# Last stage of an attention and gating layer: the enhanced unit of the last quarter moved to the end and computed row-major, with a new order of work on all engines

## The edit

The last quarter's enhanced unit becomes unit 7, behind all gate units. Its second product is made row-major: the activations are the stationary side, one bank for each strip of 128 rows, and `fused` of that quarter (gate part plus `base`) is added in the same bank by a product with the identity, in place of `back`. `base`, the sum of `hs` and the bias `fe2_b`, is made on ScalarE, where `enhanced` was made on VectorE. The last quarter's moments and inverse roots go strip by strip; strip 6 is normalised on ScalarE and strip 7 on VectorE. The lists of steps of all five engines are new, from the start of the stage. Shown are the parts with new steps, and the new lists' beginnings and ends.

```diff
-    ENHANCED, GATE = (0, 1, 4, 5), (2, 3, 6, 7)
+    ENHANCED, GATE = (0, 2, 4, 7), (1, 3, 5, 6)
...
+    ROW_ORDER = (0, 1)
...
-            if s < LAST * QS:
+            if s < STRIPS - 1:
                 sp.wait_ge(sem["o_out"], s + 1)
             else:
-                sp.wait_ge(sem["o_last"], s - LAST * QS + 1)
+                sp.wait_ge(sem["o_last"], 1)
...
+        def strip_std(i, s):
+
+            s0 = LAST * QS + s
+            pool.wait_ge(sem[f"ve{i}"], LAST + s + 1)
+            nc.gpsimd.tensor_tensor(sd[:, i, s0:s0 + 1], sd[:, i, s0:s0 + 1], keep["minus_half"][:, 0:1], ALU.pow).then_inc(sem[f"rstd{i}"], 1)
...
-        row_std(1, 2), row_std(0, 3), row_std(1, 3)
...
+        row_std(1, 2), strip_std(0, 0), strip_std(0, 1), strip_std(1, 0), strip_std(1, 1)
...
+        def row_product(s, ks):
+
+            n, u, rows = "fe2_w", ENHANCED[LAST], slice(s * P, (s + 1) * P)
+            if ks[0] == 0:
+                bank(pe, ("row", s), "f_g", LAST * QS + s + 1)
+            out = made("row", s)[:, 0:F]
+            for k in ks:
+                pe.wait_ge(sem["v_lo"], u * 2 + k // 2 + 1)
+                nc.tensor.matmul(out, v_hi[:, u % SLOTS, k, rows], hi[n][:, k], start=(k == 0), stop=False)
+                nc.tensor.matmul(out, v_hi[:, u % SLOTS, k, rows], lo[n][:, k], start=False, stop=False)
+                nc.tensor.matmul(out, v_lo[:, u % SLOTS, k, rows], hi[n][:, k], start=False, stop=False)
+
+        def row_add(s, b):
+
+            pe.wait_ge(sem["fused"], LAST * FK + b + 1)
+            last = nc.tensor.matmul(made("row", s)[:, b * P:(b + 1) * P], tg[:, LAST, b, s * P:(s + 1) * P], ident[:, :], start=False, stop=(b == FK - 1))
+            if b == FK - 1:
+                last.then_inc(sem["f_turned"], 1)
+
+        first(0, 0), turn(0), first(0, 1), turn(1), project(0), turn(2), project(1), first(1, 0), first(1, 1), first(2, 0), flip(0, 0, (0,)), flip(0, 0, (1,))
...
+        second(6, 0, (0, 1)), second(6, 0, (2, 3)), back(2, 0), back(2, 1), second(6, 1), row_product(1, (0, 1)), row_product(0, (0, 1))
+        row_product(0, (2, 3)), row_product(1, (2, 3)), row_add(0, 0), row_add(1, 0), row_add(0, 1), row_add(1, 1)
...
+        def base(b):
+            nc.scalar.activation(he[:, b, cols(LAST)], hs[:, b, cols(LAST)], ACT.Identity, bias=column("fe2_b", b)).then_inc(sem["xsum_base"], 1)
...
+        v_high(6, 1), normalise(7, 0), gate(2, 0), normalise(7, 1), gate(2, 1), silu(7, 0), silu(7, 1), v_high(7, 0), gate(3, 0), silu(7, 2)
+        silu(7, 3), v_high(7, 1), gate(3, 1), out_norm(2), out_norm(3), out_norm(4), out_norm(5), out_norm(6)
...
+        def strip_moments(i, s):
+
+            s0 = LAST * QS + s
+            dve.wait_ge(sem[f"bn{i}"], s0 + 1)
+            nc.vector.bn_aggr(mv[:, i, s0], bn[:, i, s0]).then_inc(sem[f"mv{i}"], 1)
+            dve.wait_ge(sem[f"mv{i}"], s0 + 1)
+            nc.vector.tensor_scalar(sd[:, i, s0:s0 + 1], mv[:, i, s0, 1:2], EPS, None, ALU.add).then_inc(sem[f"ve{i}"], 1)
...
+            return made("back", q)[:, s * F:(s + 1) * F] if q < LAST else made("row", s)[:, 0:F]
...
+        def strip_shift():
+
+            s0 = LAST * QS
+            dve.wait_ge(sem["rstd1"], LAST + 1)
+            stt(out=nm[:, s0:s0 + 1], in0=mv[:, 1, s0, 0:1], scalar=-1.0, in1=sd[:, 1, s0:s0 + 1], op0=ALU.mult, op1=ALU.mult).then_inc(sem["nm"], 1)
...
+        fused_stats(2, 0), fused_stats(2, 1), gated(3, 0), moments(0, 2), v_low(7, 1), fused(3, 0), fused_scaled(2, 0), gated(3, 1), fused(3, 1)
+        fused_scaled(2, 1), residual(2, 0), residual(2, 1), residual_stats(2, 0), residual_stats(2, 1), moments(1, 2), fused_stats(3, 0)
+        strip_moments(0, 0), fused_stats(3, 1), fused_scaled(3, 0), strip_moments(0, 1), shift(2), residual(3, 0), fused_scaled(3, 1)
+        residual_stats(3, 0), residual(3, 1), strip_moments(1, 0), residual_stats(3, 1), strip_moments(1, 1), strip_shift(), last_norm(1)
```

More of the change, by code:

```diff
@@ L1082, in row_std @@
             nc.gpsimd.tensor_tensor(sd[:, i, s0:s0 + QS], sd[:, i, s0:s0 + QS], keep["minus_half"][:, 0:QS], ALU.pow).then_inc(sem[f"rstd{i}"], 1)
+        def strip_std(i, s):
+            s0 = LAST * QS + s
+            pool.wait_ge(sem[f"ve{i}"], LAST + s + 1)
+            nc.gpsimd.tensor_tensor(sd[:, i, s0:s0 + 1], sd[:, i, s0:s0 + 1], keep["minus_half"][:, 0:1], ALU.pow).then_inc(sem[f"rstd{i}"], 1)
         pool.wait_ge(sem["in_own"], 48)
         pool.wait_ge(sem["tile_mm"], TILES - 1)
-        own_row(0), inverse_std(0), own_row(1), inverse_std(1), own_row(2), own_row(3), inverse_std(2), inverse_std(3), inverse_std(4), own_row(4), own_row(5)
-        inverse_std(5), own_row(6), own_row(7), row_std(0, 0), row_std(1, 0), inverse_std(6), inverse_std(7), row_std(0, 1), row_std(1, 1), row_std(0, 2)
-        row_std(1, 2), row_std(0, 3), row_std(1, 3)
+        inverse_std(0), own_row(0), own_row(1), own_row(2), own_row(3), inverse_std(1), own_row(4), inverse_std(2), inverse_std(3), own_row(5), own_row(6)
+        own_row(7), inverse_std(4), row_std(0, 0), row_std(1, 0), inverse_std(5), inverse_std(6), row_std(0, 1), inverse_std(7), row_std(1, 1), row_std(0, 2)
+        row_std(1, 2), strip_std(0, 0), strip_std(0, 1), strip_std(1, 0), strip_std(1, 1)
     def tensor(pe):
@@ L1157, in back @@
                 last.then_inc(sem["f_turned"], 1)
-        first(0, 0), turn(0), first(0, 1), first(1, 0), turn(1), project(0), turn(2), first(1, 1), project(1), first(2, 0), first(2, 1), first(3, 0)
-        flip(0, 0, (0,)), flip(0, 0, (1,)), flip(0, 1, (0, 1)), first(3, 1), first(4, 0), first(4, 1), flip(1, 0, (0,)), flip(1, 0, (1,)), flip(1, 1, (0, 1))
-        turn(3), first(5, 0), second(0, 0, (0, 1)), flip(2, 0, (0,)), first(5, 1), flip(2, 0, (1,)), second(0, 0, (2, 3)), flip(2, 1, (0, 1)), project(2)
@@ L1162, in tensor @@
[L1162 to L1165, removed]
@@ L1166, in tensor @@
-        second(4, 1), second(5, 0, (0, 1)), second(5, 0, (2, 3)), flip(7, 0, (0,)), flip(7, 0, (1,)), flip(7, 1, (0, 1)), second(5, 1), second(6, 0, (0, 1))
-        second(6, 0, (2, 3)), second(6, 1), second(7, 0, (0, 1)), second(7, 0, (2, 3)), back(2, 0), back(2, 1), second(7, 1), back(3, 0), back(3, 1)
+        def row_product(s, ks):
[8 more added lines that the diff above has]
+                nc.tensor.matmul(out, v_lo[:, u % SLOTS, k, rows], hi[n][:, k], start=False, stop=False)
@@ new lines, in row_add @@
+        def row_add(s, b):
[4 more added lines that the diff above has]
+        first(0, 0), turn(0), first(0, 1), turn(1), project(0), turn(2), project(1), first(1, 0), first(1, 1), first(2, 0), flip(0, 0, (0,)), flip(0, 0, (1,))
+        flip(0, 1, (0, 1)), first(2, 1), first(3, 0), first(3, 1), flip(1, 0, (0,)), first(4, 0), flip(1, 0, (1,)), flip(1, 1, (0, 1)), turn(3)
@@ new lines, in tensor @@
+        second(0, 0, (0, 1)), first(4, 1), second(0, 0, (2, 3)), second(0, 1), second(1, 0, (0, 1)), project(2), second(1, 0, (2, 3)), second(1, 1)
+        first(5, 0), back(0, 0), back(0, 1), flip(2, 0, (0,)), flip(2, 0, (1,)), flip(2, 1, (0, 1)), project(3), first(5, 1), flip(3, 0, (0,))
+        flip(3, 0, (1,)), flip(3, 1, (0, 1)), flip(4, 0, (0,)), flip(4, 0, (1,)), flip(4, 1, (0, 1)), first(6, 0), first(6, 1), first(7, 0)
+        second(2, 0, (0, 1)), flip(5, 0, (0,)), flip(5, 0, (1,)), flip(5, 1, (0, 1)), second(2, 0, (2, 3)), second(2, 1), second(3, 0, (0, 1))
@@ new lines, in tensor @@
+        second(3, 0, (2, 3)), second(3, 1), first(7, 1), back(1, 0), flip(6, 0, (0,)), flip(6, 0, (1,)), back(1, 1), flip(6, 1, (0, 1)), second(4, 0, (0, 1))
+        second(4, 0, (2, 3)), second(4, 1), second(5, 0, (0, 1)), second(5, 0, (2, 3)), second(5, 1), flip(7, 0, (0,)), flip(7, 0, (1,)), flip(7, 1, (0, 1))
+        second(6, 0, (0, 1)), second(6, 0, (2, 3)), back(2, 0), back(2, 1), second(6, 1), row_product(1, (0, 1)), row_product(0, (0, 1))
+        row_product(0, (2, 3)), row_product(1, (2, 3)), row_add(0, 0), row_add(1, 0), row_add(0, 1), row_add(1, 1)
@@ L1169, in scalar @@
     def scalar(act):
         def x_sum(k):
-            nc.scalar.copy(keep["xsum"][:, k * P:(k + 1) * P], ps[:, k, COLS - P:COLS]).then_inc(sem["xsum"], 1)
+            nc.scalar.copy(keep["xsum"][:, k * P:(k + 1) * P], ps[:, k, COLS - P:COLS]).then_inc(sem["xsum_base"], 1)
         def row(s):
@@ L1216, in scalar @@
         act.wait_ge(sem["strip"], FK)
[L1217 to L1224, removed]
@@ L1225, in scalar @@
-        gate(3, 0), out_norm(3), gate(3, 1), out_norm(4), out_norm(5)
+        x_sum(0), x_sum(1), row(0), row(1), row(2), a_high(0), row(3), row(4), row(5), a_high(1), ha_high(0), a_high(2), row(6), ha_high(1), normalise(0, 0)
+        normalise(0, 1), silu(0, 0), silu(0, 1), v_high(0, 0), row(7), normalise(1, 0), silu(0, 2), silu(0, 3), v_high(0, 1), normalise(1, 1), silu(1, 0)
+        a_high(3), silu(1, 1), v_high(1, 0), silu(1, 2), silu(1, 3), v_high(1, 1), normalise(2, 0), normalise(2, 1), ha_high(2), gate(0, 0), gate(0, 1)
@@ new lines, in scalar @@
```

(51 more changed lines are left out.)

## What the kernel has to compute

```python
Wh = x @ W
h_attn = softmax(where(adj > 0, leaky(e), -9e15)) @ Wh
h_enh = silu(_ln(Wh @ fe1_w + fe1_b) * fe_ln_g + fe_ln_b) @ fe2_w + fe2_b
hs = ...                                   # a state-space part, made earlier
comb = concatenate([h_attn, hs], axis=1)
g = sigmoid(silu(_ln(comb @ g1_w + g1_b) * g_ln_g + g_ln_b) @ g2_w + g2_b)
fused = g * h_attn + (1.0 - g) * hs + h_enh
out = _layernorm(x + (_ln(fused) * ln_g + ln_b))
```

## Where the time went without the edit

| | before |
|---|---|
| median of 3 runs | 342.37 us (342.07 to 344.08) |
| the profiled execution, its own time | 342.06 us |
| its span on the slowest core, core 2 | 340.0 us |
| spans of the cores | 336.9 to 340.0 us |
| TensorE (PE) busy in the span | 325.6 us, 96% |
| VectorE (DVE) | 300.6 us, 88% |
| ScalarE (ACT) | 225.8 us, 66% |
| GpSimd (POOL) | 18.0 us, 5% |

### One profiled run, no edit

One profiled execution on the slowest core, in us unless ns is written; L12 is line 12 of the kernel. 1 busy time (PEld: TensorE's weight loads), 2 busy tenths in 40 slices (PEclk: granted clock), 3 DMA queues, 4 the chain that ended last, 5 costly groups with the idle time before them and its releaser, 6 DMA issues.

```text
span 340.0 us, 6405 instructions; the slowest of 8 cores (336.9 to 340.0 us)
## 1 busy us (share of the span) xinstructions
PE 325.6 (96%) x2277; PEld 297.9 (88%) x2277; DVE 300.6 (88%) x555; ACT 225.8 (66%) x411; POOL 18.0 (5%) x32
## 2 busy tenths in 40 slices
PE   7998999999999999999999999999999999999970
PEld 6873887479999999999999999999998889998960
DVE  2379899689999999999999999999949779898986
ACT  4468645276667878877778787778734367859741
POOL 0000000000000000000000000000000221401112
PEclk9999989999999999999999999999999999999995
DMA  7997699976779999998999999991200000000001
GB/s 173 308 336 253 214 292 296 309 275 181 278 244 310 293 334 310 343 309 252 310 328 334 327 329 324 331 342 42 64 4 3 0 2 0 2 1 31 2 31 62
DMA packets 25509, 69.54 MB, mean 205 GB/s; under 512 B 2178, under 2 KB 15234, under 8 KB 21380
## 3 DMA queue, kind: packets, MB, share of 16 engines
q1 hardware_dynamic: 25476, 69.12, 63.4%
HBM read 68.05 MB, written 1.06 MB: 203 GB/s over the span
## 4 chain that ended last, share of the span: by engine, by line
PE 91%; ACT 2%; DVE 2%; issue 1%; DMA 1%; POOL 0%; POOLq 0%; DVEq 0%; SPq 0%
PE ps L794 18%; PE ps L791 18%; PE ps L790 18%; PE ps L407 4%; PE ps L1121 3%; PE ps L1122 3%; PE ps L1123 3%; PE ps L129 3%; PE ps L131 3%; PE ps L130 3%; PE ps L1145 2%; PE ps L1144 2%; PE ps L1146 2%; PE ps L1133 2%; DMA early_xt_raw<-xt_own 1%
## 5 line engine op out<-in xcount | busy, mean ns | idle before, releaser
L790 PE MATMUL ps<-ring_g_hi,ring_w_hi 128*128 128x258 f32 x504 | 124.0, 283 | 0.0
L791 PE MATMUL ps<-ring_g_lo,ring_w_hi 128*128 128x258 f32 x504 | 123.6, 282 | 0.0
L791 PEld LDWEIGHTS ps<-ring_g_lo,ring_w_hi 128*128 128x128 f32 x504 | 95.5, 190 | 0.2 <-issue 0.2
L790 PEld LDWEIGHTS ps<-ring_g_hi,ring_w_hi 128*128 128x128 f32 x504 | 95.2, 189 | 0.4 <-issue 0.4
L832 ACT ACTIVATE ring_w_hi<-ring_m 128x1024 fp32r<-128x1024 f32 x64 | 67.8, 1059 | 39.5 <-DVE ring_m L900 20.2
L900 DVE SCALAR_TENSOR_TENSOR ring_m<-he,q_all,ring_adj 128x1024 f32<-128x1024 f32 x64 | 81.7, 1276 | 0.0
L906 DVE SCALAR_TENSOR_TENSOR ring_w_lo<-ring_m,ring_w_hi 128x1024 fp32r<-128x1024 f32 x64 | 77.9, 1216 | 0.9 <-ACT ring_w_hi L832 0.9
L794 PE MATMUL ps<-ring_g_hi,ring_w_lo 128*128 128x258 f32 x504 | 71.0, 283 | 0.0
L794 PEld LDWEIGHTS ps<-ring_g_hi,ring_w_lo 128*128 128x128 f32 x504 | 65.1, 189 | 0.0
L818 ACT ACTIVATE ring_x_in<-ring_x_in,f_all 128x256 f32<-128x256 f32 x64 | 32.0, 501 | 1.2 <-DMA ring_x_in<-x_chunks 1.2
L912 DVE TENSOR_TENSOR ring_g_lo<-ring_x_in,ring_g_hi 128x516 fp32r<-128x516 f32 x32 | 22.0, 689 | 1.9 <-ACT ring_g_hi L826 1.7
(11 more groups left out here) (201 smaller groups left out, 541.1 us busy)
## 6 DMA issues: line engine op xcount, KB each, us to landing
ring_adj<-adj_chunks SPq DMA_DIRECT2D x32, 1024.0 KB, 9.3
early_x_sb<-x_chunks SPq DMA_DIRECT2D x16, 512.0 KB, 9.3
ring_x_in<-x_chunks SPq DMA_DIRECT2D x32, 256.0 KB, 9.2
ring_xt_slot<-xt_slices SPq DMA_DIRECT2D x16, 512.0 KB, 11.0
early_xt_raw<-xt_own SPq DMA_DIRECT2D x4, 256.0 KB, 5.0
long_W_hz_raw<-W_hz SPq DMA_DIRECT2D x1, 1024.0 KB, 10.9
late_g_w_raw<-g_w SPq DMA_DIRECT2D x1, 1024.0 KB, 11.5
late_fe_w_raw<-fe_w SPq DMA_DIRECT2D x2, 512.0 KB, 9.9
```

What stands on the lines that cost most here:

```text
L790: nc.tensor.matmul(ps[:, s, 0:FE], w, g_hi[:, c % GC, k], start=begin, stop=False)
L791: nc.tensor.matmul(ps[:, s, 0:FE], w, g_lo[:, c % GC, k], start=False, stop=False)
```

## Measured

Change in run time: -0.48%.

The changed kernel takes 342.06 us (median of 21 runs) where the kernel before takes 343.84 us in the runs beside it: a ratio of 0.9952, 95% interval 0.9931 to 0.9972, so about 1.6 us less, with an interval of 1.0 to 2.4 us. The medians are those of all 21 runs, while the ratio leaves out the slow ones, two of the kernel before and three of the changed one. The kernel is faster by half a per cent. The time lies in the range that was forecast, and the likeliest case was 1.7 us less. That forecast of 340.7 us started from the first three runs of the kernel before (342.37 us); in all its 21 runs that kernel is at 343.84 us, so it is the difference that is to be compared.

The account below looks back on a forecast made before the run. TensorE and VectorE were taken to share the last stage's bound: 6.9 us in place of 9.1 behind the products gains 2.2, VectorE takes part back, leaving 1.7 us. Likeliest 340.7 us, between 338.9 and 342.6.

Parts of the forecast that it names:

- the range that was forecast: Whole kernel: between 338.9 and 342.6 us, with a chance of 0.86 of staying within 1%.
- the likeliest case: Whole kernel: 340.7 us, a gain of 1.7 us.
- TensorE and VectorE share the bound: Last stage: TensorE busy in all of 320 to 325 us, VectorE for 4.05; then 4.00 and 4.32 of five.
- The products still end at 328.5: End of the gate's last product on TensorE: assumed to stay at about 328.5 us, for a gain of 2.2.
- 6.9 us in place of 9.1 behind the products: Behind the last product: 0.9 us of additions plus 6.0 us of VectorE replace a 9.1 us chain, gaining 2.2.
- the 6.0 that were counted: VectorE behind the additions: about 4.9 us for two strips, one power of 0.7, one normalisation of 0.4.
- the first 4.9 us: VectorE, two strips: four statistics of 0.4, four scalings and sums of 0.44, four aggregate and addition pairs of 0.35.
- its next step: VectorE around the last products: it must do quarter 2's work in either order and may take back part of 2.2.
- A net relief of 0.8 us, and the rest from idle time: VectorE: about 0.8 us less work; the remaining gain from its idle time, 0.95 us in 320 to 325.
- a fused gate that is ready before the last product: End of the stage: with the enhanced unit last, only the row-major additions stand behind the last product.
- one normalisation less: VectorE: loses one normalisation and two evaluations of 0.47 us, gains single-strip steps of 0.17; net about 0.8 us.
- The way to the other side: Stage start: a gate unit ahead of an enhanced one; TensorE waits some 3 us, kernel 343.7 us; no separate chance given.

## Afterwards

### Why the prediction was right, and where its steps were not

**The main cause.** The kernel is 0.5% faster (ratio 0.9952, interval 0.9931 to 0.9972) because the last quarter's enhanced product is made row-major and the gate part is added to it in PSUM. That takes two evaluations (the steps that add bias and `hs` to the product, each 0.48 us) off VectorE's row of work at the very end, where that row sets the time. With the row-major product undone, and all else of the change kept, the last stage takes 83.08 us in place of 81.90: this part is worth 1.18 us of the 1.38 us that the stage became shorter (83.28 before). The stage is the last part of the kernel, from TensorE's first product of the x rows to VectorE's last normalisation. The enhanced unit last with the new order of work gives 0.21 us. The strip-wise end (moments, inverse roots and normalisation of the last two strips one strip at a time) gives nothing that can be told from zero.

**What bounds the stage.** The prediction said that TensorE and VectorE share the bound, with nothing to hide what follows the last product. This holds in a sharper form. TensorE works on to its last product; its start was at 74.28 or 74.29 us of the stage in six of eight kernels, however the lists were ordered. The end is set by VectorE's backlog, the work that it does without a longer pause behind the last low part (`v_low`). With 0.74 us more of TensorE's work put ahead of the final additions the stage was 81.92 us, 0.02 more. In the changed kernel the sum lies ready in PSUM at 332.82 us and VectorE reads it at 333.84 us.

**"The products still end at 328.5".** The prediction kept the end of TensorE's products where it was. The last one starts 0.35 us later in the stage. The prediction gave the sum of `hs` and the bias to ScalarE free of charge. It costs 0.34 us: a step of 0.51 us on ScalarE delays a normalisation by at least 0.34 us, and TensorE then waits 0.36 us for it. With the sum made on VectorE, 16 us ahead of its last low part and so ahead of its backlog, the stage took 81.56 us, 0.34 less than the change as it is. Made on VectorE in the backlog, it took 82.08 us.

**"6.9 us in place of 9.1 behind the products".** From the end of the last product to the end of the last normalisation it was 9.1 us before and is 7.4 us after. The 0.9 us for the additions came out. But the 6.9 us were counted as if VectorE were free when the additions end; it comes 1.0 us later, having quarter 2, the one before the last, to finish, and then needs 5.5 us, not the 6.0 that were counted (the listed terms of the first 4.9 us of these make 4.8). The prediction did allow for VectorE in its next step and took 0.5 us off.

**"A net relief of 0.8 us, and the rest from idle time".** Over the whole stage VectorE is busy for 69.9 us, 0.6 less than before, and idle for 12.0 us, 0.7 less. So this sum came out near in both its terms, 1.4 us in all against the forecast 1.7. But it is not VectorE's total that sets the time: with the sum of `hs` and the bias made early on VectorE, it was busy for 70.4 us, and the stage was shorter, 81.56 us. That the total came near is in part luck, since the terms below missed in both directions.

**The split.** The prediction read the gain as that of a fused gate that is ready before the last product. But that, without the row-major product and without the strip-wise end, moved the stage only from 83.28 to 83.07 us, although it took 2.1 us out of the work behind the last low part: the last low part comes 1.87 us later in turn, since the joined steps now stand ahead of it. The step that failed is the price of the evaluations. Two of 0.47 us were booked as part of a relief of 0.8 us on VectorE. Taken out of the backlog they gave 1.53 us: each holds VectorE for 0.59 us, since the next step waits for its result, and the first one waited another 0.38 us for the product. Less the 0.34 us that the new step on ScalarE costs, that is the 1.18 us above, within 0.01.

**The normalisation given to ScalarE and the strips.** The prediction booked one normalisation less, and single-strip steps of 0.17 us against it. By the runs, the strip-wise end is worth nothing on the new order (83.08 us with it, 83.07 without) and 0.04 us on the old one (83.24 against 83.28). On the new order it saves 0.49 us behind the last statistics and spends 0.50 us before. The addition on one column takes 0.15 us and on two 0.17, so that halving a step saves next to nothing and doubles the number of steps. The Trainium skill, "VectorE: DVE Perf Modes", section "The TRN2 errata — SBUF-src ops pay a fixed extra latency per instruction", says that the latency of SBUF is exposed between instructions, so that a large tile pays it once and many small tiles pay it each. The trace agrees in so far as these two durations hardly differ.

**The way to the other side.** The prediction's strongest rival was that the gate unit ahead of an enhanced one at the start of the stage makes TensorE wait some 3 us. No wait of TensorE at the stage's start is in the trace; the only one of the stage above 0.1 us is the 0.36 us in its middle.

### What to carry to other kernels

When one engine closes a kernel with a row of work of its own, find the last point at which it still waited for others; only what lies behind that point is worth anything, and moving steps ahead of it pays only if there was idle time to take them. Take work out there altogether: a bias and a residual can be prepared early and an addition made in PSUM, and each dependent step removed gives its wait for its own result as well as its busy time. An engine at 66% of the span, as ScalarE here, is not free: look at who waits for it next before giving it work, and place the step where the receiving engine has a pause.

### What the runs showed of the hardware that was not expected

- A product of plain f32 with the identity took twice as long here as a transpose of the same size. The four additions of 128 x 128 appear as eight records of 271 to 275 ns that follow each other at 0.11 us, 0.89 us from the first to where a ninth would start; in the kernel before, four transposes appear as four records and take 0.44 us of the chain, with a granted clock of 1.00.
- With the instruction lists fixed, the last stage of some 82 us repeats to within 0.07 us over the eight cores of an execution, while the long stage ahead of it, which streams from HBM, ends up to 5.5 us apart (251.5 and 257.0 us). From one execution to the next, the start of TensorE's last product agrees within 0.01 us in six kernels that give TensorE the same work ahead of it. So a change of 0.1 us in the last stage is visible in one execution's cores, where the times of 21 runs leave an interval of 1.4 us.
- An inverse root on GpSimd takes 0.54 us for one column and 0.69 us for two in most of its records in the stage's end; single ones take longer, 0.80 us for one column and 0.81 and 1.06 us for two (kernel after, core 0).
